# Four-layer graph network: sixteen dot products issued singly, new orders on all engines, and 512-column filler products

## The edit

The warm-up falls from 18 products to 7, and fourteen single 512-column products (`fill`) are put among TensorE's calls: nine before the first value products, four later in layer 0, one in stage D. `columns` becomes `column`, one dot product for each call, with no scratch ring and no semaphore wait between dots; its unused output goes to tiles that are still free. The lists of all four engines and the bank table are reordered throughout (some 190 lines each on TensorE, ScalarE and VectorE). The opening, cut:

```diff
-WARM_UP = 18
+WARM_UP = 7
-DOTS = {
-    "w3c0": KC, "w2c0": HEADS, "w2c1": HEADS, "w3c1": KC, "w4c0": KC, "w4c1": KC,
-}
...
+            def fill(i, after=None):
+                bank_free(after)
+                once(pe, i, "ones")
+                mm(bank("fill", i), ones[:, :], ones[:, :].unsqueeze(1).to_broadcast([P, BANK_WORDS // P, P]), True, True)
...
             warm_up()
+            fill(0)
             turn_w1(1)
+            fill(1)
...
+            fill(7, after=("w1tc1", 0))
+            score_columns(1)
+            turn_norm(0, 0)
+            turn_norm(0, 1)
+            fill(8)
             spread_b1()
             turn_w1(0)
-            score_columns(1, after=("w1tc1", 0))
-            turn_norm(0, 0, after=("b1p", 0))
-            turn_norm(0, 1)
-            score_columns(0)
-            bilinear_right(after=("coefl1", 0))
-            values0(0, 0, after=("coefl0", 0))
-            values0(0, 1, after=("lo0", 1))
-            bilinear_bias(after=("t1c", 0))
-            values0(1, 0, after=("xbl", 0))
-            values0(1, 1, after=("xbl", 1))
+            values0(1, 0, after=("coefl1", 0))
+            values0(1, 1, after=("lo0", 1))
+            score_columns(0, after=("w1tc0", 0))
+            bilinear_right(after=("lo0", 0))
+            values0(0, 0, after=("b1p", 0))
...
+            bilinear_whole(after=("lo0", 2))
+            scores0(0, after=("xbl", 0))
+            fill(9, after=("xbr", 1))
+            scores0(1, after=("t1c", 0))
...
+            fill(10, after=("eu", 1))
+            attend0(2, after=("pc", 3))
+            attend0(3, after=("az", 6))
+            fill(11, after=("pc", 2))
...
+            fill(12, after=("b2s", 0))
...
+            fill(13, after=("rl2", 7))
...
 (ScalarE)
             w1_high(1)
-            bias1()
+            relu_copy0(0)
+            relu_copy0(1)
+            coef_high(1)
             w1_high(0)
             copy_w1t0()
-            coef_high(1)
-            relu_copy0(0)
-            relu_copy0(1)
             coef_high(0)
+            bias1()
...
 (VectorE)
-                if dots[0] >= SLOTS:
-                    dve.wait_ge(sem("dots"), dots[0] - SLOTS + 1)
-                dots[0] += 1
-                return nc.vector.scalar_tensor_tensor(out=scratch, in0=w, scalar=factor, in1=v, op0=ALU.mult, op1=ALU.mult,
-                                                      accum_out=into).then_inc(sem("dots"), 1)
...
+            def column(i, j, c):
...
+                if j == 0 and c == 0:
+                    dve.wait_ge(sem(f"w{i}_in"), 16)
+                    dve.wait_ge(sem("rows_in"), 16)
+                n = j * (HEADS if i == 2 else KC) + c
+                p, g = where(n if i < 4 else GRAPHS // 2 + n)
+                unused = val[:, p, g, 0:DIM] if i == 2 else flat2(hTf[:, p, g, :, :])
+                nc.vector.scalar_tensor_tensor(out=unused, in0=w_in[:, c, 0:DIM], scalar=factors[j], in1=rows_s[:, row + j, :],
+                                               op0=ALU.mult, op1=ALU.mult, accum_out=w_in[:, c, DIM + j:DIM + j + 1])\
+                    .then_inc(sem(f"d{i}"), 1)
...
-            w1_low(1)
-            statistics(0, 0)
-            copy_w1t1()
-            mean_and_variance(0, 0)
-            statistics(0, 1)
-            above_mean(0, 0)
-            mean_and_variance(0, 1)
+            statistics(0, 0)
+            mean_and_variance(0, 0)
+            copy_w1t1()
+            statistics(0, 1)
+            mean_and_variance(0, 1)
+            above_mean(0, 0)
             above_mean(0, 1)
-            w1_low(0)
-            coef_low(1)
             low_h0(0)
+            coef_low(1)
+            w1_low(1)
             low_h0(1)
+            w1_low(0)
```

More of the change, by code:

```diff
@@ new lines, in _ @@
+            values0(0, 0, after=("b1p", 0))
+            turn_norm(0, 2, after=("xbr", 0))
+            turn_norm(0, 3, after=("coefl0", 0))
+            values0(0, 1)
+            turn_norm(0, 4)
+            turn_norm(0, 5)
+            bilinear_whole(after=("lo0", 2))
+            scores0(0, after=("xbl", 0))
+            fill(9, after=("xbr", 1))
+            scores0(1, after=("t1c", 0))
+            values0(1, 2, after=("xbl", 1))
+            values0(1, 3, after=("lo0", 4))
+            values0(0, 2, after=("lo0", 5))
@@ new lines, in _ @@
+            values0(0, 3, after=("az", 1))
+            values0(0, 4, after=("az", 0))
+            values0(1, 4, after=("xbl", 2))
+            turn_norm(0, 6, after=("lo0", 3))
+            scores0(2, after=("xbr", 2))
+            values0(1, 5, after=("xbr", 3))
+            turn_norm(0, 7, after=("xbl", 3))
+            scores0(3)
+            turn_weights0(0, after=("xbl", 4))
+            turn_weights0(1, after=("lo0", 6))
+            values0(1, 6, after=("az", 2))
+            bilinear_bias(after=("xbr", 4))
@@ new lines, in _ @@
+            scores0(4, after=("az", 3))
+            values0(0, 5, after=("xbr", 5))
+            attend0(0, after=("pc", 0))
+            attend0(1, after=("pc", 1))
+            values0(0, 6, after=("xbl", 5))
+            scores0(5, after=("xbr", 6))
+            values0(0, 7, after=("lo0", 7))
+            values0(1, 7, after=("eu", 0))
+            turn_weights0(2, after=("az", 4))
+            turn_weights0(3, after=("xbl", 6))
+            scores0(6, after=("az", 5))
+            scores0(7, after=("xbr", 7))
@@ new lines, in _ @@
+            turn_weights("B", 0, after=("mxB", 1))
+            turn_weights("B", 1, after=("xn", 2))
+            scores("B", 2, after=("mxB", 0))
+            turn_weights0(5)
+            scores("B", 3)
+            attend("B", 0, after=("pcB", 0))
+            attend0(4, after=("xn", 3))
+            attend("B", 1, after=("mxB", 2))
+            turn_weights0(6, after=("rsB", 0))
+            turn_weights0(7, after=("pc", 5))
+            turn_weights("B", 2, after=("pcB", 1))
+            attend0(5, after=("pc", 4))
@@ new lines, in _ @@
+            attend0(6, after=("pc", 6))
+            turn_weights("B", 3, after=("pc", 7))
+            attend("B", 2, after=("eu", 4))
+            attend0(7, after=("pcB", 2))
+            attend("B", 3, after=("pcB", 3))
+            values_b(4, after=("eu", 5))
+            turn_norm_whole(0, after=("eu", 6))
+            values_b(5, after=("mxB", 3))
+            values_b(6, after=("rsB", 2))
+            values_c(0, after=("eu", 7))
+            scores("B", 4, after=("xn", 5))
+            scores("B", 5, after=("ml", 0))
@@ new lines, in _ @@
+            scores("B", 6, after=("xn", 6))
+            queries(0, after=("xn", 4))
+            turn_weights("B", 4, after=("rsB", 3))
+            values_b(7, after=("mxB", 4))
+            turn_norm_whole(1, after=("mxB", 6))
+            scores_c(0, after=("gc", 0))
+            scores("B", 7, after=("pcB", 4))
+            turn_weights("B", 5, after=("xn", 7))
+            scores_c(1, after=("mxB", 5))
+            turn_weights("B", 6, after=("rl1", 1))
+            attend("B", 4, after=("vb", 0))
@@ new lines, in _ @@
+            attend("B", 5, after=("pcB", 5))
+            turn_weights("B", 7, after=("mxB", 7))
+            values_c(1, after=("rl1", 0))
+            attend("B", 6, after=("rsB", 4))
+            attend("B", 7, after=("pcB", 7))
+            turn_weights("C", 0, after=("rsB", 5))
+            queries(1, after=("pcB", 6))
+            attend("C", 0, after=("rsB", 7))
+            values_c(2, after=("pcC", 0))
+            turn_norm_whole(2, after=("rsB", 6))
+            values_c(3, after=("exC", 1))
@@ new lines, in _ @@
+            turn_norm_whole(3, after=("gc", 1))
+            turn_weights("C", 1, after=("mC", 0))
+            scores_c(2, after=("rl1", 2))
+            scores_c(3, after=("exC", 0))
+            attend("C", 1, after=("pcC", 1))
+            queries(2, after=("vb", 1))
+            turn_norm(2, 0, after=("exC", 3))
+            turn_weights("C", 2, after=("rl1", 3))
+            values_c(4, after=("vb", 2))
+            turn_weights("C", 3, after=("mC", 1))
+            values("D", 0, after=("exC", 2))
@@ new lines, in _ @@
+            attend("C", 2, after=("pcC", 2))
+            attend("C", 3, after=("pcC", 3))
+            scores("D", 0, after=("gc", 2))
+            queries(3, after=("vb", 3))
+            scores_c(4, after=("wcD", 0))
+            values_c(5, after=("mC", 2))
+            scores_c(5, after=("mxD", 0))
+            scores_c(6, after=("vb", 4))
+            turn_weights("D", 0, after=("exC", 4))
+            turn_norm(2, 1, after=("gc", 3))
+            scores_c(7, after=("rl2", 0))
+            attend("D", 0, after=("mC", 3))
@@ new lines, in _ @@
+            turn_weights("C", 4, after=("exC", 5))
+            values("D", 1, after=("pcD", 0))
+            turn_norm(2, 2, after=("rl2", 1))
+            values_c(6, after=("rsB", 1))
+            turn_weights("C", 5, after=("mD", 0))
+            scores("D", 1, after=("wcD", 1))
+            turn_weights("C", 6, after=("pcC", 4))
```

(373 more changed lines are left out.)

666 lines of the change are left out of this document (177 added, 489 removed), and 27 rows, old and new, of tables (BANK, GROUPS).

## What the kernel has to compute

```python
h = jnp.maximum(_layernorm(x), 0.0)      # before each layer
# layer 0: four-head attention (W1, 256 -> 4x128), ELU, one-head attention (W2, 512 -> 256)
xl = (x @ W).reshape(B, N, H, F)
e = leaky_relu(asrc[:, :, None, :] + adst[:, None, :, :], 0.2)       # asrc = xl . a_src, adst = xl . a_dst
e = where(mask[..., None], e, NEG_INF); attn = softmax(e, axis=1)
out = einsum('bsdh,bshf->bdhf', attn, xl) + bias
# layer 1: bilinear scores
h = einsum('bni,oi->bno', x, W) + b
scores = einsum('bmj,bnj->bmn', einsum('bmi,ij->bmj', h, attn), h)   # masked softmax, times h, ELU
# layer 2: additive scores, softmax, only the 16 largest weights of a row kept, times Wh, ELU
# layer 3: additive scores, slope 0.1, masked softmax, times hidden, ELU
```

## Baseline

| what | value |
|---|---|
| time, median of 2 runs | 132.05 us (132.0 to 132.09) |
| profiled execution: its own time / span of the slowest core (core 3) | 132.11 us / 130.4 us |
| spans of the 8 cores | 129.2 to 130.4 us |
| TensorE busy (products / weight loads) | 120.4 us (92%) / 104.8 us (80%) |
| VectorE busy | 110.6 us (85%), 405 instructions |
| ScalarE busy | 88.6 us (68%) |
| GpSimd busy | 63.7 us (49%) |
| chain that ended last | TensorE 60%, VectorE 23%, ScalarE 7%, issue 4%, GpSimd 3% |
| DMA | 6.22 MB, nearly all loads in the first 20 us |

### Its profile

How to read it: one execution, slowest core, us unless ns; L and a number is a source line. 1 busy time by engine, 2 the same in 40 slices (tenths; PEclk the granted TensorE clock), 3 DMA queues, 4 the chain that set the end, 5 groups by cost and what they waited for, 6 DMA issues and landing times.

```text
span 130.4 us, 2792 instructions; the slowest of 8 cores (129.2 to 130.4 us)
## 1 busy us (share of the span) xinstructions
PE 120.4 (92%) x812; PEld 104.8 (80%) x812; DVE 110.6 (85%) x405; ACT 88.6 (68%) x319; POOL 63.7 (49%) x95
## 2 busy tenths in 40 slices
PE   6999999999798799899999999999999899999960
PEld 5768899999697698699999899988978667677620
DVE  1358399999999999988998789858989999999672
ACT  3225109999798943989444636468778999698970
POOL 3021353355382864475755475947877244253220
PEclk9998699999999999999999999999999999999996
DMA  3899970000000000000000000000000000000223
GB/s 105 218 330 286 344 247 8 3 0 0 0 5 0 0 0 5 0 0 3 0 8 0 3 0 5 0 0 0 3 5 0 0 0 0 0 5 28 97 91 111
DMA packets 4257, 6.22 MB, mean 48 GB/s; under 512 B 657, under 2 KB 2705, under 8 KB 4114
## 3 DMA queue, kind: packets, MB, share of 16 engines
q1 hardware_dynamic: 3952, 6.03, 14.4%
q10 hardware_dynamic: 290, 0.01, 0.1%
HBM read 4.99 MB, written 1.05 MB: 46 GB/s over the span
## 4 chain that ended last, share of the span: by engine, by line
PE 60%; DVE 23%; ACT 7%; issue 4%; POOL 3%; DVEq 0%; ACTq 0%
PE ps L457 49%; DVE scratch L1238 3%; PE ps L640 2%; PE ps L557 2%; ACT val L1002 2%; DVE work L1360 2%; DVE nmax L1350 2%; PE ps L581 2%; DVE work L1343 2%; ACT work L989 1%; ACT work L1018 1%; POOL rstd L330 1%; DVE work L1443 1%; PE ps L590 1%; PE ps L546 1%
## 5 line engine op out<-in xcount | busy, mean ns | idle before, releaser
L330 POOL TENSOR_TENSOR rstd<-mv,minus_half 128x1 f32<-128x1 f32 x32 | 19.6, 620 | 23.9 <-DVE mv L1313 23.5
L457 PE MATMUL ps<-w_s,split 128*128 128x260 f32 (+1 forms) x192 | 27.5, 292 | 0.0
L457 PEld LDWEIGHTS ps<-w_s,split 128*128 128x128 f32 x192 | 24.6, 192 | 0.3
L457 PE MATMUL ps<-val,work 128*128 128x256 f32 x64 | 17.9, 387 | 0.5 <-issue 0.3
L457 PE MATMUL ps<-w_in,hTf 128*128 128x258 f32 x64 | 16.2, 387 | 0.4 <-ACT hTf L951 0.4
L354 POOL TENSOR_SCALAR work<-work,rden 128x128 f32<-128x128 f32 x24 | 9.1, 382 | 14.7 <-DVE rden L1409 14.5
L348 POOL TENSOR_TENSOR split<-work,split 128x512 fp32r<-128x512 f32 x8 | 10.8, 1347 | 7.5 <-DVE split L1380 7.5
L1306 DVE BATCH_NORM_STATS2 stats<-res 128x6 f32<-128x256 f32 x32 | 13.0, 416 | 1.7 <-POOL res L361 1.6
L965 ACT ACTIVATE work<-work,nmax 128x128 f32<-128x128 f32 x32 | 12.6, 421 | 1.9 <-DVE nmax L1350 1.9
L457 PEld LDWEIGHTS ps<-w_in,hTf 128*128 128x128 f32 x64 | 11.4, 190 | 2.4 <-issue 0.8
L336 POOL TENSOR_TENSOR work<-work,rden 128x512 f32<-128x512 f32 x8 | 8.7, 1086 | 8.3 <-DVE rden L1355 8.3
(11 more groups left out here) (111 smaller groups left out, 304.3 us busy)
## 6 DMA issues: line engine op xcount, KB each, us to landing
w_in<-in_w SPq DMA_DIRECT2D x4, 256.0 KB, 7.9
res<-in_x SPq DMA_DIRECT2D x4, 256.0 KB, 6.4
rows_s<-in_rows SPq DMA_DIRECT2D x1, 1024.0 KB, 10.8
out<-res SPq DMA_DIRECT2D x8, 128.0 KB, 1.8
adj_s<-in_adj SPq DMA_DIRECT2D x2, 256.0 KB, 7.1
w_in<-in_w SPq DMA_DIRECT2D x1, 512.0 KB, 9.0
wl_in<-in_wl SPq DMA_DIRECT2D x1, 256.0 KB, 5.1
alt_in<-in_alt SPq DMA_DIRECT2D x1, 256.0 KB, 5.7
```

What stands on the lines that cost most here:

```text
L330: nc.gpsimd.tensor_tensor(rstd[:, p, g:g + 1], mv[:, p, g, 1:2], minus_half[:, :], ALU.pow)\
L457: return nc.tensor.matmul(out_, lhsT, rhs, start=start, stop=stop)
```

## Measured

The kernel now needs 4.5% less time.

The changed kernel takes 125.99 us (median of 9 runs, 125.44 to 126.47) against 132.07 us before: a ratio of 0.9545 with a 95% interval of 0.9524 to 0.9566, 4.5% faster. The profiled execution took 126.46 us with a span of 124.7 us on its slowest core (core 0); the eight spans are 123.3 to 124.7 us, with clocks of 0.990 to 0.997. The forecast was 129.3 us, and its range began at 126.6.

The account below looks back on a forecast made before the run. Bounds: the waiting opening, then VectorE without a gap (33 to 54 us), then TensorE almost without one (to 88 us). Sum: 2.8 + 1 + 0.4 - 1.4 = 2.8 us off, giving 129.3 us, range 126.6 to 132.4.

Parts of the forecast that it names:

- Splitting the dots changes when the sixteen run, not their work.: VectorE's sixteen dot products: splitting them into single calls moves them in time but leaves their work unchanged; no term in the sum.
- Early start of 2.8 us plus 1 us from value products put first.: Opening: eleven fewer warm-up products start the transposes 2.5 to 3 us earlier; value products before the bilinear product mostly remove a 2.04 us wait.
- A steady clock worth at most 1.0 us, 0.4 in the sum: TensorE's clock: steadiness gains at most the 1.0 us between core 3 (clock 0.978) and core 0 (1.000); counted as 0.4 us.
- nine fillers that merely sit in waiting time: TensorE: nine of the fourteen fillers, 0.35 us each at most, lie where it waits for copies and inputs in any case.
- Late fillers at up to 1.7 us, 1.4 in the sum: TensorE: the five later fillers cost up to 1.7 us where it has only 2.63 us idle; counted as 1.4 us lost.
- The later orders may give or take 2 us.: Later stages: their new order may gain or lose 2 us, as no row of the profile shows its waits.
- The way to the other side: transfers pace the pairs and the early start is waited away.: Pairs of graphs: transfers, not the warm-up, set the pace; late fillers add 1.7 us; about 133.5 us, no chance of its own.

## Afterwards

### Why the forecast had the direction right and the size wrong

The forecast was 129.3 us with a range of 126.6 to 132.4; the kernel takes 125.99. The main cause of the outcome is one that the forecast put at nothing. Of VectorE's sixteen dot products (weights times attention rows, both in SBUF) seven started during 128x512 GpSimd instructions before the change and were held up to their end: up to 1.51 us for work of 0.41 us, 11.6 us for the sixteen. In the new order they take 6.6 us. With the dots of the old kernel replaced by sums of one SBUF operand, at the same places, the kernel took 129.24 us instead of 132.38, so being held cost the old kernel 3.1 us, half of the 6.1 us gained. In the changed kernel the longest dot takes 0.70 us; that its order wins back these 3.1 us is read from this, as no run moved the real dots alone.

- **Step that failed: "Splitting the dots changes when the sixteen run, not their work."** The term stood at 0 in the sum and measured about 3.1 us. When they run is what sets their time. The page before had the sign: 766 ns mean for a 128x256 dot, beside 366 to 478 ns for the page's other VectorE operations of nearly the same size. The forecast itself called VectorE gapless from 33 to 54 us (21.00 of 21.00), so 5 us off its work, most of it there, could be expected to reach the time in good part until TensorE filled up, which it now has (21.00 of 21.00). This agrees with the Trainium skill, "SBUF — State Buffer", section "Who interferes with whom": a VectorE instruction with two SBUF inputs contends with a GpSimd instruction that reads SBUF, and the one that comes second is blocked. The runs agree: dots that started during a 128x512 GpSimd instruction ended 0.28 to 0.29 us behind its end, the dot that started 0.16 us ahead of GpSimd took 0.41 us while GpSimd's instruction then took 1.40 us instead of the 1.29 us beside a one-input sum, and the one-input sums (391 to 414 ns) were never held.
- **Early start of 2.8 us plus 1 us from value products put first.** Right in kind, too large. The copy of the first weight transposes moved from 7.94 to 5.91 us (on core 0 from 8.74, by 2.8 us), but VectorE's first scaling of value products from 16.21 to 14.33 us on the slowest core of each run, 1.9 us, and by 1.0 us on core 0. Two things were mis-sized. One warm-up product was taken at a mean of 0.35 us, so that seven would end near 3.7 us; without a filler behind them the seven took 3.36 us, 0.48 us each, and ended at 4.6 us, so the eleven that went were worth about 2.9 us on the slowest core before (6.23 - 3.36), not 3.8. And the fillers take part of the early start, as the next point says. Putting the eleven warm-up products back into the changed kernel cost 2.7 us (128.72), nearly all of it ahead of the first scaling. The opening isn't one term, though: the changed opening in front of the old continuation, with one-operand sums, took 130.57 us, more than the sums alone; there TensorE met a wait of 0.78 us and then fell to half rate on seven of eight cores.
- **A steady clock worth at most 1.0 us, 0.4 in the sum, and nine fillers that merely sit in waiting time.** Against the old kernel the bound held: its slowest core, with the bilinear products in part at half rate (3.39 us), reached the first scaling 0.9 us behind core 0, and in the changed kernel these products take 1.97 us on every core. By this comparison 0.9 of the 1.9 us ahead of the first scaling go with the clock. The fillers don't only fill waits: without them the first score columns start at 6.05 to 6.42 us, with them at 6.98 to 8.12 us. What they bring is larger, and had no term. They are what makes the short warm-up pay: without them the changed kernel took 130.48 us, 4.5 us more, and the old kernel with a warm-up of seven took 134.69 us, 2.3 us more than it had. The Trainium skill, "TensorE: Matmul & The Clock Gate", section "What's actually happening", says that the array starts throttled and that activity releases it; the runs agree, with eight bilinear products at 3.76 us before the release and 1.97 us behind it.
- **Late fillers at up to 1.7 us, 1.4 in the sum.** Without the five late ones the kernel took 125.74 us instead of 125.99: 0.25 us, with overlapping intervals.
- **The later orders may give or take 2 us.** Counted from the first scaling to the end, the old kernel needs 114.3 us, the old one with one-operand sums 111.2, the changed one 110.2. That leaves 1.0 us for everything else in the later lists, other VectorE operations held less by GpSimd among it (the mask operations, 2.0 to 1.1 us). This rest wasn't taken apart, and it is approximate, as the two orders don't have quite the same work ahead of the first scaling.
- **The way to the other side: transfers pace the pairs and the early start is waited away.** It didn't come about: with the longer warm-up in the changed kernel the first score columns started 2.2 us later (mean of the cores) and the ends came 2.3 us later, so transfers absorbed nothing.

In sum: on the slowest cores 1.9 us ahead of the first scaling and 3.8 behind it make the 5.7 us between the spans (130.4 and 124.7).

### What to carry to other kernels

Where a group's mean duration is far above its median, look at what GpSimd does in those microseconds before calling the work fixed; move two-operand SBUF operations of VectorE to where GpSimd is idle, or give them one SBUF operand. Shorten a warm-up only together with an opening that leaves TensorE no gap, fillers included: here the short warm-up alone cost 2.3 us, and the short warm-up in the new order without fillers gave away 4.5 us. To split a gain, find a point that every core passes, and compare what lies ahead of it and behind it.

### What the runs showed of the hardware

- The granted clock in the profile can read 1.00 while products take twice their time: in the changed kernel without fillers it was 1.00 on core 3 up to 11.6 us, where the first score-column products and the bias products took 1.84 and 2.07 us against 0.95 and 1.12 us at the full rate. A low value (0.50, 0.58) was seen only on cores that had first reached the full rate. Durations, compared between cores, are the safer sign.
- In the old kernel with the new opening and one-operand sums, a wait of 0.78 us on TensorE was followed by half rate for about 3 to 7 us on seven of eight cores, and by none on the eighth (core 5, clock 0.997). That the wait caused it isn't shown: the unchanged old kernel fell to 0.50 at 11 to 12 us on three of its eight cores too. The same program can so leave its cores 1 to 5 us apart (123.5 to 128.8 us without fillers).
- Only GpSimd's wide instructions held dots: in the changed kernel a dot that started at 75.82 us, during a GpSimd instruction on 128x1 elements (75.57 to 76.12 us), took 0.41 us like an undisturbed one.
